# Two feed-forward stacks: which products TensorE issues in halves

### Which function is being tuned?

```python
def attn_layer(x, Wqkv, qs, ksc, Wo):      # 16 heads of 64, windows of 32 rows
    q, k, v = split_heads(x @ Wqkv)        # 128 -> 3 * 1024
    q, k = l2norm(q) * qs, l2norm(k) * ksc
    q, k = rotate(q, cos * scale, sin * scale), rotate(k, cos / scale, sin / scale)
    out = local_attention(q, k, v)         # each window sees itself and the one before, masked
    return merge_heads(out) @ Wo

def ffn_layer(x, g, bln, W1, b1, W2, b2):
    a, gate = split(layernorm(x, g, bln) @ W1 + b1)
    return a * gelu(gate) @ W2 + b2

for i in range(6):
    x = attn_layer(shift_tokens(x), Wqkv[i], q_scale[i], k_scale[i], Wo[i]) + x
    x = ffn_layer(shift_tokens(x), ln_g[i], ln_b[i], W1[i], b1[i], W2[i], b2[i]) + x

x = x + retention(layernorm(x))
x = x + stack(layernorm(x))
x = x + mixer(layernorm(x))
x = x + stack(layernorm(x))
```

### What was edited?

It exchanges five members of the set of 17: the products gate 1, gate 2, k1 at T = 1, v0 at T = 1 and v1 at T = 1 are issued whole, and center, k0 at T = 0, v0 at T = 0, v0 at T = 3 and v1 at T = 0 in halves. It also quarters the first 26 projections of the first stack and not 25; the 26th is q0 of the fifth tile, which is issued whole before. The second stack's number stays 17.

```diff
 HALVED = {
-    ("gate", 1), ("gate", 2), ("k0", 1), ("k0", 2), ("k0", 3), ("k1", 0),
-    ("k1", 1), ("lin", 0), ("lin", 1), ("q0", 1), ("q0", 3), ("q1", 0),
-    ("q1", 2), ("v0", 1), ("v1", 1), ("v1", 2), ("v1", 3),
+    ("center", 0), ("k0", 0), ("k0", 1), ("k0", 2), ("k0", 3), ("k1", 0),
+    ("lin", 0), ("lin", 1), ("q0", 1), ("q0", 3), ("q1", 0), ("q1", 2),
+    ("v0", 0), ("v0", 3), ("v1", 0), ("v1", 2), ("v1", 3),
 }
-QUARTERED = (25, 17)
+QUARTERED = (26, 17)
```

### What does the profiler show before the change?

The page is one execution under the profiler, slowest core; times in us unless marked ns, Lnnn a source line. Parts: engine busy times, 40 slices in busy tenths (PEclk is TensorE's granted clock), DMA queues, the critical chain, the costliest instruction groups (busy, mean ns, idle before and its releaser), DMA issues. The chain is left out here.

```text
span 3574.6 us, 155458 instructions
## 1 busy us (share of the span) xinstructions
PE 3361.5 (94%) x61984; PEld 2510.7 (70%) x61984; DVE 3342.9 (94%) x11899; ACT 2241.5 (63%) x4043; POOL 2703.8 (76%) x2440
## 2 busy tenths in 40 slices
PE   7799999999999999987699679999999999999997
PEld 4677777777777777763466467777777777777775
DVE  7899999999999999965799799999999999999995
ACT  2466776777776767654422156776767676777774
POOL 1798888888888888843144288888888888888882
PEclk9899999999999999998799699999999999999999
DMA  1122232222322222220000112222232222222222
GB/s 45 52 73 66 58 75 61 73 63 65 75 63 60 71 64 53 56 53 17 1 1 1 36 38 73 63 64 71 59 76 63 61 74 63 59 74 58 57 54 55
DMA packets 133392, 200.33 MB, mean 56 GB/s; under 512 B 36544, under 2 KB 67264, under 8 KB 132544
## 3 DMA queue, kind: packets, MB, share of 16 engines
q1 hardware_dynamic: 132672, 190.39, 21.7%
HBM read 38.21 MB, written 1.05 MB: 11 GB/s over the span
## 5 line engine op out<-in xcount | busy, mean ns | idle before, releaser
L621 PE MATMUL stack_work<-stack_w_qkv,stack_xst 128*128 128x256 f32 (+2 forms) x3760 | 1168.8, 440 | 19.7 <-ACT stack_sq L900 15.8
L1370 POOL TENSOR_TENSOR stack_roped<-stack_rot_c,stack_rot_s 128x512 f32<-128x512 f32 x768 | 978.2, 1286 | 226.3 <-PE stack_work L631 114.1
L1380 POOL TENSOR_TENSOR stack_roped<-stack_roped,stack_rnorm 128x512 f32<-128x512 f32 x768 | 790.6, 1043 | 161.3 <-DVE stack_rnorm L1147 161.3
L900 ACT ACTIVATE stack_sq<-stack_work 128x512 f32<-128x512 f32 x768 | 457.2, 595 | 524.3 <-DVE stack_rot_s L1115 518.5
L621 PEld LDWEIGHTS stack_work<-stack_w_qkv,stack_xst 128*128 128x128 f32 x3760 | 647.2, 194 | 143.3 <-issue 39.4
L1113 DVE TENSOR_TENSOR stack_rot_c<-stack_work,rot_tables 128x512 f32<-128x512 f32 x768 | 516.2, 672 | 20.1 <-PE stack_work L621 17.2
L1115 DVE TENSOR_TENSOR stack_rot_s<-stack_work,rot_tables 128x512 f32<-128x512 f32 x768 | 519.3, 676 | 0.0
L1124 DVE TENSOR_REDUCE stack_ssq<-stack_sq 128x8 f32<-128x512 f32 x768 | 512.5, 672 | 3.3
L1158 DVE CUSTOM_DVE_ANT_0 stack_s_m<-stack_bank_s,band 128x64 f32<-128x64 f32 x3072 | 468.7, 215 | 12.1 <-PE stack_bank_s L646 8.7
L631 PE MATMUL stack_work<-ident,stack_roped 128*128 128x128 f32 x3072 | 434.7, 277 | 17.9 <-ACT stack_sq L900 10.2
L1396 POOL TENSOR_TENSOR stack_s_m<-stack_s_m,stack_inv 128x512 f32<-128x512 f32 x384 | 413.3, 1076 | 24.5 <-DVE stack_inv L1176 24.5
(11 more groups left out here) (256 smaller groups left out, 5387.0 us busy)
## 6 DMA issues: line engine op xcount, KB each, us to landing
stack_p_pairs<-stack_p_turned SPq DMA_DIRECT2D x1536, 64.0 KB
stack_v_even<-stack_v_nat SPq DMA_DIRECT2D x384, 128.0 KB, 2.4
stack_w_qkv<-table_ffn_qkv SPq DMA_DIRECT2D x192, 96.0 KB
stack_w_o<-table_ffn_wo SPq DMA_DIRECT2D x12, 512.0 KB, 3.8
stack_w<-table_ffn_w SPq DMA_DIRECT2D x12, 384.0 KB, 3.4
stack_w<-table_ffn_w SPq DMA_DIRECT2D x12, 192.0 KB, 3.3
x_outer<-L_attn_a_X SPq DMA_DIRECT2D x4, 256.0 KB, 9.0
ret_xpos<-table_xpos SPq DMA_DIRECT2D x1, 1024.0 KB, 8.5
```

The costliest lines, as they stand in the source:

```text
L621: last = pe.matmul(bank[:, s], xst[:, g.row, P * T:P * (T + 1)], w_qkv[:, g.half, col:col + 512 // pieces], start=True, stop=True)
L900: act.activation(sq[:, i % 2, :], work[(BANK["p_" + c][T] + g.row) % 4][:, :], ACT.Square).then_inc(done["squared_" + c], 1)
L1370: pool.tensor_tensor(roped[:, i, T % 2, :], rot_c[:, i % 2, :], rot_s[:, i % 2, :], ALU.add).then_inc(done["roped_" + c], 1)
L1380: pool.tensor_tensor(r, r, rnorm[:, T % 2, i, :].unsqueeze(2).broadcast_to([P, 8, HD]), ALU.mult).then_inc(done["united_" + c], 1)
```

### What were the times without the change?

| | |
|---|---|
| median of 3 runs | 3584.49 us (3578.26 to 3599.98) |
| profiled execution | 3576.72 us, span 3574.6 us |
| TensorE matmuls | 3361.5 us busy (94%), 61984 instructions |
| TensorE weight loads | 2510.7 us (70%), 61984 instructions |
| VectorE | 3342.9 us (94%) |
| ScalarE | 2241.5 us (63%) |
| GpSimd | 2703.8 us (76%) |
| chain that ended last | TensorE 24%, VectorE 14%, issue 4% of the span |

### What was predicted before the run?

The prediction took TensorE and VectorE together to bound the stacks. With no work removed and the exchange at 0, its terms summed to zero with some microseconds either way: 3581 us, 8 times in 10 between 3560 and 3603 us.

### Faster or slower?

About level: a run takes 0.27% less time than it did.

| | before | after |
|---|---|---|
| median of 19 runs each | 3585.51 us (3575.01 to 3602.43) | 3577.12 us (3566.84 to 3584.54) |
| ratio | | 0.9973, 95% interval 0.9963 to 0.9984 |
| profiled execution | 3576.72 us, span 3574.6 us | 3574.18 us, span 3572.4 us |
| TensorE matmuls | 61984, 3361.5 us busy | 61986, 3361.6 us busy |

By the ratio the change gains 0.27% of 3585.5 us, or 9.6 us (6 to 13 us by the interval). The two medians alone differ by 8.4 us. The profiled execution of the kernel before was fast for this kernel (only two of its 19 runs were faster), so the two spans differ by less.

What follows compares the result with a forecast made beforehand.

Steps and rivals of the forecast that it cites:

- TensorE and VectorE are both full, so only work taken from both, or time hidden in their busy shares, pays: In the stacks: TensorE busy 398 us and VectorE 396 us in 400 us of the second; the change takes no work away.
- That VectorE, busy 99%, would hold the gain back: In the stacks: VectorE, 99% busy, holds back any gain from removing TensorE's idle time; no separate size given.
- The exchange of halved products sums to 0: Per group of four tiles, five products become whole and five halved; whole takes 1.02 us, halved 1.03 us; sum 0.
- What moves is the place in TensorE's stream, and issue gaps are where it would show: Instructions shift at most 16 places; weight-load gaps in scores and weighted values, 37.9 and 23.9 us in 800 us, could matter.
- Zero with some microseconds either way: Whole kernel: sum zero; removing the scores' matmul idle time everywhere over some 2,800 us of stacks would give about 7 us.
- The strongest way to slower, gaps that grow by new places: TensorE's gaps, some 215 us over both stacks, grow by a fifth unhidden: 3626 us; slower by over 1%: 0.07.

### Why was the prediction right, and which of its steps missed?

The main cause of the gain is where the block boundaries of TensorE's instruction stream fall. With only the 26th early product in quarters and the old halves, which shifts the boundaries by 12 rows and leaves the instructions of the second stack as they were, the kernel took 3578.45 us against 3588.91 us, ratio 0.9970 (0.9957 to 0.9983).

TensorE reads its program in blocks of 256 instructions (one packet of 16,384 bytes on its instruction queue to 256 of its 126,424 rows in the trace), and a group of four tiles is exactly ten blocks long, so all ten boundaries recur at the same places. They are counted here from the variance product. Behind the third one comes the fetch of the block that starts at the fourth, in the midst of the weighted values of the group's fourth tile. In 18 full groups in the midst of each stack (from 370 to 1465 us and from 2318 to 3411 us), this fetch started up to 6.8 us behind the third boundary before the change. TensorE went on no sooner than 2.2 to 2.7 us after a fetch had started, so where it came late TensorE stood still, for up to 1.2 us. This added 98 ns a group on average to a sequence of 1999 ns, in three traces. After the change, with the boundary 20 rows earlier, the fetch started within 1.0 us in the first stack and 2.4 us in the second, and the sequence took 1999 ns in all 72 full groups of two traces.

- **TensorE and VectorE are both full, so only work taken from both, or time hidden in their busy shares, pays: right, and it was the second.** They are full before and after (398.6 and 397.2 us busy in 400 us after). The busy share hid stalls whose loss did shorten the program: the full groups of both stacks took 2189.0 us on average before (three traces) and 2185.4 us after (two traces of the change, and one of the kernel with only the 26th product quartered). That VectorE, busy 99%, would hold the gain back didn't come true: the stalls of 36 groups sum to 3.5 us, and the groups became 3.6 us shorter.
- **The exchange of halved products sums to 0: right within the noise of some 5 us.** With the old set of halves and only the 26th early product in quarters the ratio was 0.9970, against 0.9973 for the whole change.
- **What moves is the place in TensorE's stream, and issue gaps are where it would show: right, but the wrong gaps were weighed.** The prediction put up the gaps of the weight loads in the scores and the weighted values, 37.9 and 23.9 us in 800 us, and of the matmuls' idle time only that of the scores, 2.0 us. They are 38.3, 23.1 and 1.9 us after. The one that went is the matmuls' idle time in the weighted values, 0.7 us in the same 800 us, which the prediction left out. Such waits were few: one to three in those 18 groups of a stack, 0.3 to 1.0 us each, every one at a block boundary.
- **Zero with some microseconds either way: the term was under-sized.** 3581 us was forecast and 3577.12 us measured, within 3560 to 3603 us; the median of before is 3585.51 us. The range would have held any gain up to 25 us, so its holding says little of the mechanism. The forecast allowed about 7 us for the idle time that reaches the matmuls, and took it from the scores, whose idle time stayed. The gain is 9.6 us, 6 to 13 us by its interval. About 98 ns in each of some 44 groups are 4 us. The stretches behind these groups up to the last variance product of each stack are together some 4 us shorter in the traces of after (278.9 us against 282.5 us, and 280.6 us with only the 26th product quartered), by a cause that wasn't isolated. That makes some 8 us, inside the interval; the rest isn't assigned.
- **The strongest way to slower, gaps that grow by new places: a real way, over-sized.** With two early products fewer in quarters, which puts the boundaries 20 rows later than before, the kernel took 3600.08 us, ratio 1.0043 (1.0012 to 1.0074), not 3626 us. The stalls in the weighted values of the first stack's full groups rose from 0.9 to 6.9 and 6.2 us in two traces.

A larger stall of the same kind stayed. At the eighth boundary, in the scores, TensorE stops for 0.3 to 0.5 us a group on average, in the three traces of before and in the two of after. The change moves this boundary too, but the fetch of its block starts 1.3 to 1.5 us later behind the seventh boundary (in the median), as much as the block ahead of it grows.

Two explanations were tried and dropped. One was that a block needs 4 us from boundary to boundary: it expected 3655 us for the boundaries 20 rows later, and a block passed in 2.0 us cost no more at its end than one of 3.9 us before, as its fetch had started ahead of the boundary before it. The other was that the fetch waits for the DMA engines behind the copies of values and probabilities: with two thirds of the DMA bytes taken away (190.39 to 63.77 MB) the fetch was still up to 7.0 us late and the weighted values of the fourth tile took 2352 and 2266 ns in the two stacks.

What remains open is, first, why the fetch is late for some places of the third boundary and prompt for others. It was late in many groups wherever the boundary fell 15 rows or more behind the first row of the output product before it (15 to 42 in the kernels measured), and prompt where it fell 12 rows or fewer behind it, but for one group in each trace of after. In that product, which follows a wait, one row takes some 55 ns and not 7 ns, and the late fetches start at a few fixed rows of the slow products behind it. That suggests the sequencer's own progress between waits, but no run isolated it. Second, with the new halves and 25 quartered products the kernel took 3583.91 us, ratio 0.9986 (0.9974 to 0.9999), though its one trace has 128 ns a group of these stalls, more than the kernel before. So the fourth tile's weighted values are not all that the places and the halves act on.

(The Trainium skill, "Runtime: NRT & Kernel Launch", section "Instruction fetch mechanics", calls the cost of crossing a block mostly hidden. For eight or nine boundaries of ten the traces agree; at the others they show stops of up to 1.2 us before the change and 0.9 us after it, and the measurement decides.)

### What carries over to other kernels?

When an edit only shifts instructions, fold the engine's instruction starts by 256 rows and look for gaps that no semaphore ends: if they sit on one row, the instruction fetch is the likely cause, and a few extra cheap instructions ahead of the loop can move it (12 rows were worth 0.3% here). If the loop's length is a multiple of a block the places recur in every pass, which makes a good place worth keeping and a bad one costly, so count the rows again after every edit. Look at the few longest gaps of the matmuls, not at the sum of the gaps of the weight loads.

### What did the runs show of the hardware that was not expected?

- A boundary can stop TensorE for 1.2 us in code that starts a row every 6 to 8 ns, and for 1.5 us in a trace with the boundaries 20 rows later than before. In the stalls of the weighted values TensorE went on some 1.2 to 1.6 us after the record of the fetch had ended (the fetches last 0.9 to 1.5 us there).
- The fetch isn't tied to the boundary: for one and the same boundary it started from 0.4 us before to 6.8 us after it, and with the boundaries 20 rows later another fetch was regularly started some 0.5 us ahead. Six rows of program changed the fetch behind the third boundary from always prompt to scattered: with the new halves and 25 quartered products that boundary is at row 651 behind the variance product in the first stack and at 657 in the second.
- Two executions of one kernel can differ between the stacks and not in them. The full groups took 2188.3 and 2189.3 us in two traces of the kernel before, which are 13 us apart in their spans; 11 of the 13 us lie between the full groups of the first stack and those of the second. From 1550 to 2250 us, around the mixer, the first ran at a mean granted clock of 0.89 of the full clock and the second at 0.87:

```profile
1550.00:2250.00 700.00, 578.84 (x5703) 393.02 (x5698) 577.53 (x1437) 292.26 (x504) 336.22 (x273) 0.89 0.10 27
```
```profile
1550.00:2250.00 700.00, 581.48 (x5476) 391.53 (x5475) 567.17 (x1389) 284.77 (x491) 325.17 (x264) 0.87 0.10 26
```
